# Graph network, four layers: GpSimd's counter row waits for the step rows instead of for the end of preparation

### What is the reference?

```python
edge_index = jnp.stack([src, dst])
h = jnp.maximum(_layernorm(x, axis=-1), 0.0)
x = x + _L0_gnn_ref(h, edge_weight, ...)      # feat[src]*w, segment_sum, dense 192->96
h = jnp.maximum(_layernorm(x, axis=-1), 0.0)
x = x + _L1_gnn_ref(h, edge_index, edge_attr_32, ...)   # relu(x[src] + edge_attr @ We + be), sum, 2 dense, batch norm
h = jnp.maximum(_layernorm(x, axis=-1), 0.0)
x = x + _L2_gnn_ref(h, src, dst, ...)         # softmax of relu(feat[src]) by destination, dense
h = jnp.maximum(_layernorm(x, axis=-1), 0.0)
x = x + _L3_gnn_ref(h, ..., edge_index)       # attention with segment max, exp, sum, tanh
```

### What does the change do?

GpSimd waits for a different semaphore ahead of the counter row. `s_dp` reaches 5 + 3·SCH (SCH is 13) with VectorE's last copy of the preparation (L1235); `s_rows` reaches 1 when VectorE has written the step rows (L1155), before the normalization. Nothing else is touched: the waits of the gathers behind it stay.

```diff
             pool.indirect_dma_start(o, None, t, bass.IndirectOffsetOnAxis(ap=ti[:, c:c + 1], axis=0))\
                 .then_inc(s_er, 16)
-            pool.wait_ge(s_dp, 5 + 3 * SCH)
+            pool.wait_ge(s_rows, 1)
             pool.iota(count, pattern=[[1, SW]], base=0, channel_multiplier=0, ...).then_inc(s_io, 1)
             for L in range(4):
                 ...
                 pool.wait_ge(tab_wr[L], 16 * CH if L < 3 else 16 * NB + 16)
```

### What does the profiler show before the change?

One profiled execution on the slowest core, in us unless ns is written; L12 is line 12 of the kernel. 1 busy time (PEld: TensorE's weight loads), 2 busy tenths in 40 slices (PEclk: granted clock), 3 DMA queues, 4 the chain that ended last, 5 costly groups with the idle time before them and its releaser, 6 DMA issues.

```text
span 8550.6 us, 180776 instructions
## 1 busy us (share of the span) xinstructions
PE 5583.6 (65%) x18593; PEld 4057.0 (47%) x18594; DVE 5253.9 (61%) x20462; ACT 1757.7 (21%) x7045; POOL 6028.9 (71%) x6313
## 2 busy tenths in 40 slices
PE   3777777677765565565625666666665777777775
PEld 2445454445644444444414544444443555555554
DVE  5555555655666666666675655555555766776777
ACT  1000000000322222222330111111112333333334
POOL 4777777777277777777607777777775777777775
PEclk6555555655555555555566666666665555555555
DMA  5434434443233333333312333333332333333332
GB/s 101 96 90 100 96 93 96 94 94 94 60 82 81 81 82 81 81 82 81 66 49 76 82 81 82 82 82 81 82 82 60 70 70 70 71 69 71 70 69 62
DMA packets 978043, 682.65 MB, mean 80 GB/s; under 512 B 749245, under 2 KB 849805, under 8 KB 977740
## 3 DMA queue, kind: packets, MB, share of 16 engines
q0 software_dynamic: 226320, 388.68, 20.7%
q10 hardware_dynamic: 579188, 256.12, 11.6%
q1 hardware_dynamic: 172232, 35.27, 2.3%
HBM read 564.29 MB, written 115.11 MB: 79 GB/s over the span
## 4 chain that ended last, share of the span: by engine, by line
POOL 54%; issue 27%; PE 6%; DVE 5%; DMA 4%; DVEq 2%; POOLq 1%; ACT 1%; SPq 0%; ACTq 0%
POOL gathered_rows L586 41%; POOL R L586 13%; PE PS L707 3%; DMA gathered_rows<-table,staged_index 2%; DMA R<-table,staged_index 2%; DVEq L1283 1%; DVEq L1275 1%; PE PS L695 0%; PE PS L662 0%; POOLq L584 0%; DVE R L1359 0%; PE PS L670 0%; DVE work L1295 0%; POOL R L566 0%; PE PS L671 0%
## 5 line engine op out<-in xcount | busy, mean ns | idle before, releaser
L586 POOL DMA_INDIRECT gathered_rows<-table,staged_index x4689 | 4467.4, 953 | 1814.9 <-issue 1393.9
L707 PE MATMUL PS<-gathered_rows,work 128*128 x6656 | 2083.7, 464 | 1315.8 <-DVE work L1295 576.9
L707 PEld LDWEIGHTS PS<-gathered_rows,work 128*128 128x128 f32 x6656 | 1573.4, 298 | 2105.9 <-issue 2081.7
L1318 DVE TENSOR_TENSOR R<-R,PS 128x96 f32 (+1 forms) x4992 | 1434.5, 287 | 1198.7 <-PE PS L707 1077.2
L586 POOL DMA_INDIRECT R<-table,staged_index x1563 | 1487.3, 952 | 524.0 <-issue 461.1
L707 PE MATMUL PS<-work 128*128 128x96 f32 x3328 | 1169.1, 475 | 801.5 <-ACT work L964 798.4
L762 PE MATMUL PS<-gathered_rows,work 128*128 128x98 f32 x3328 | 1175.8, 471 | 352.9 <-ACT gathered_rows L1087 208.7
L707 PEld LDWEIGHTS PS<-work 128*128 128x128 f32 x3328 | 834.3, 311 | 1136.5 <-ACT work L964 1093.4
L1295 DVE TENSOR_SCALAR work<-iota,dst_in_block 128x128 f32<-128x128 f32 x3328 | 998.3, 300 | 400.5 <-issue 390.4
L762 PEld LDWEIGHTS PS<-gathered_rows,work 128*128 128x128 f32 x3328 | 853.1, 317 | 509.9 <-ACT gathered_rows L1087 265.3
L1310 DVE TENSOR_TENSOR work<-gathered_rows,R 128x96 f32<-128x96 f32 x1664 | 435.6, 262 | 660.0 <-ACTq L905 656.1
(11 more groups left out here) (351 smaller groups left out, 3702.7 us busy)
## 6 DMA issues: line engine op xcount, KB each, us to landing
edge_products<-R ACTq DMA_DIRECT2D x416, 192.0 KB
R<-edge_products ACTq DMA_DIRECT2D x1664, 48.0 KB
gathered_rows<-table,staged_index POOLq DMA_INDIRECT x4689
R<-dst_rows_of_step ACTq DMA_DIRECT2D x208, 256.0 KB
R<-in_eaT ACTq DMA_DIRECT2D x416, 64.0 KB
R<-table,staged_index POOLq DMA_INDIRECT x1563
staged_index<-src_of_tile SPq DMA_DIRECT2D x588, 4.0 KB
table<-R SPq DMA_DIRECT2D x14, 672.0 KB, 4.3
```

The lines of the kernel that those rows point to most:

```text
L586: pool.indirect_dma_start(ering[L][:, k % SLOTS[L], 0:W], None, tab[L], bass.IndirectOffsetOnAxis(ap=ib[:, k % COLS:k % COLS + 1], axis=0) ...
L707: pe.matmul(PS[:, k % 4, 0:W], sel[:, k % 4, :], rhs, start=True, stop=True).then_inc(summed[L], 1)
L1318: dve.tensor_tensor(ab, ab, PS[:, k % 4, 0:W], ALU.add).then_inc(added, 1)
```

### What were the times without the change?

| | |
|---|---|
| median of 3 | 8556.44 us (8552.62 to 8560.64) |
| the profiled execution | 8552.48 us, span 8550.6 us |
| GpSimd busy | 6028.9 us (71%), x6313 |
| TensorE matmul busy | 5583.6 us (65%) |
| VectorE busy | 5253.9 us (61%) |
| chain that ended last | POOL 54%, issue 27%, PE 6%, DVE 5%, DMA 4% |
| of it, first three layers' and last layer's gathers (L586) | 41% + 13% |

### What happened to the run time?

The edit hardly moved the run time (-0.22%).

The changed kernel takes 8536.99 us (median of 20, 8530.86 to 8543.36) against 8557.67 us for the kernel before (median of 20, 8549.25 to 8564.04): 20.7 us less, ratio 0.9978 with an interval of 0.9971 to 0.9984. That interval is 14 to 25 us of 8557.67.

What follows compares the result with a forecast made beforehand. The prediction took GpSimd's gather issue to bound the kernel: gathers starting about 22 us earlier, less 2 or 3 us lost, move everything by about 19 us, 8556.4 − 19 = 8537 us, between 8528 and 8552.

Steps and rivals of the forecast that it cites:

- GpSimd sets the pace of the first layer, one gather per 1.25 us: First layer: GpSimd bounds the kernel, issuing a gather every 1.25 us and waiting for free slots only 2.4 us in all.
- The counter row written while GpSimd is idle, at no cost: Preparation: the counter row is written right after the 26 preparation gathers, while GpSimd would be idle anyway.
- The first gather 22 us earlier, between 20 and 26, with the table complete at about 122 us: First layer's start: gathers wait for the table alone, complete between 118.6 and 124.4 us, and start about 22 us earlier.
- 2 or 3 us lost to VectorE's preparation and the segment stores: Gathers of 122 to 142 us run against VectorE's preparation and ScalarE's segment-row stores, losing an estimated 2 or 3 us.
- their difference of 19: Whole kernel: the first layer, and all behind it, moves by about 19 us, from 8556.4 to 8537.
- The gather held beside the memset stays, at a later gather: First layer: the 9.31 us gather beside VectorE's 7.90 us memset stays, at a later gather.
- The ring of 32 slots takes the head start, with TensorE and VectorE starting near 165 us: First layer: some 27 tiles wait rather than 11; tile 32, due at about 173 us, hardly waits for a slot.
- The strongest way to the other side, early gathers and saturated stores holding each other up until the ring is full: Stores of 130 to 155 us stall GpSimd, memset some 10 us later, ring full before VectorE starts; gain eaten, 8560 us.

### Why was the prediction right?

The main cause of the measured gain: the first layer's gathers start when the table is written instead of after VectorE's last preparation copy, at 126.00 us instead of 144.39, and since GpSimd issues gathers one after the other for the whole layer and hardly waits for anything else, the layer and all behind it move by as much (last gather of the layer 18.4 us earlier, second layer 19.2 us, median total 20.7 us lower with an interval of 14 to 25). With the counter row early and the gathers held by the old condition the kernel took 8557.61 us against 8554.54 for the kernel before, no gain; with the gathers released at 135.67 us it took 8545.19, 9.3 us less for 8.7 us of head start.

Point by point:

- **GpSimd sets the pace of the first layer, one gather per 1.25 us.** Right. It waited 4.0 us for slots in the layer, 0.3 us at most at once. The Trainium skill's "GPSIMD Engine Reference", section Key points, says that indirect gathers can be issued by this engine only, so the work cannot go to another one; in this trace all 1,563 gathers of the layer are GpSimd's.
- **The counter row written while GpSimd is idle, at no cost.** This term was put at nothing, and it cost about 1.5 us. GpSimd was idle there, but VectorE was not: beside the counter row (1.54 us) a VectorE instruction of 128 x 14 took 1.74 us instead of 0.17, and the stores of the table were issued from 97.80 us instead of 96.34. All five kernels with the early counter row (the changed one and the four variants of it) show the 1.74 us. With the counter row early and the gathers held, the first gather came at 145.88 us, so the 1.5 us that the row had taken ahead of the gathers were not won.
- **The first gather 22 us earlier, between 20 and 26, with the table complete at about 122 us.** Mis-sized, and outside its bounds: it was 18.4 us. The first gather, released by the table's landing, started at 126.00, just behind the use of the readback (125.58): the table landed at the late end of what the rows of before allowed and not in the middle. The later preparation accounts for 1.2 us (readback) to 1.5 us (stores) of the 3.6 that were missing.
- **2 or 3 us lost to VectorE's preparation and the segment stores.** Too large. Gathers 0 to 16 took 21.55 us (126.00 to 147.55), where 16 times 1.25 are 20.0. The excess is at gathers beside single VectorE instructions, 1.66 us beside a tensor_scalar and 1.73 us beside a cast. By gather 32 only 0.6 us of it were left (49.05 us from gather 0 to 32, against 48.45 before), mostly because the gather beside the memset was held 8.47 us instead of 9.31, and at the last gather of the layer nothing (18.4 us ahead, as at the first). So the two estimates, 22 and 3, were both too large by about 3 us, and their difference of 19 was met by luck: 17.8 at gather 32, 18.4 at the layer's end, 19.2 at the second layer.
- **The gather held beside the memset stays, at a later gather.** Right: number 27 (counted from 0) instead of number 10. With the memset in 14 pieces no gather was held.
- **The ring of 32 slots takes the head start, with TensorE and VectorE starting near 165 us.** Right for the ring, and with little to spare; the start of the consumers was 169 us and not 165. With only 16 tiles allowed ahead in the first round, gather 16 waited 28.16 us and the kernel took 8561.85 us against 8554.54 for the kernel before, no gain. With the memset in 14 pieces, gather 32 waited 9.15 us for a slot. In the changed kernel gather 32 did not wait; it came at 175.05 and not at 173.
- **The strongest way to the other side, early gathers and saturated stores holding each other up until the ring is full.** It did not happen. The memset began at 160.96 us instead of 157.40, but with the counter row early and the gathers held by the old condition it began later still, at 163.42; so the 3.6 us are not laid to the early gathers. About 1.5 us of them are the preparation that ran later, the rest is not explained. GpSimd issued its gathers at the usual 1.25 us through the saturated stretch.

### What carries over to other kernels?

An engine that issues in order and sets the pace should meet no wait that belongs to a later consumer: look at its longest wait in the preparation, ask which of the instructions behind it need that condition, and release the others at their own. The gain is the distance to the next condition (here the table's landing), provided the buffers between can hold the work of that time; count the slots against it before hoping for more. And look at what the other engines do where the moved instruction now stands: here 1.54 us of work in GpSimd's idle time cost VectorE's preparation about as much.

### What did the runs show of the hardware that was not expected?

GpSimd can hold VectorE. A VectorE tensor_scalar of 128 x 14 f32 took 1.74 us beside GpSimd's counter row (an iota of 1.54 us) and ended as it did, at about 77.4 us; without the row beside it, it took 0.17 us.

VectorE can hold GpSimd too. In the first layer a single memset of 128 x 9408 f32 to 0.0 holds a gather until 0.9 us after its own end (8.47 us after the change, 9.31 us before), while with 14 memsets of 128 x 672 back to back (9.81 us) the gathers beside them took 0.94 us each. The size alone does not decide. The third layer has two memsets of 128 x 9408, the first to 1e-30 and the second to 0.0. Timeline of the changed kernel, 4455 to 4500 us:

```profile
4465.96 7.90 DVE L1322 MEMSET R<- 128x9408 f32 x1 [2.03 <-issue]
...
4472.58 0.95 POOL L586 DMA_INDIRECT gathered_rows<-table,staged_index  x1 [0.30 <-issue]
4473.83 0.95 POOL L586 DMA_INDIRECT gathered_rows<-table,staged_index  x1 [0.30 <-issue]
4475.08 9.48 POOL L586 DMA_INDIRECT gathered_rows<-table,staged_index  x1 [0.30 <-issue]
4475.77 7.90 DVE L1323 MEMSET R<- 128x9408 f32 x1 [1.91 <-issue]
```

All seven gathers that start beside the first memset take 0.95 us; the one beside the second takes 9.48 us, and in the kernel before it is the same (0.94 to 0.95 us, and 9.48 us). The two memsets start 9.81 us apart, as long as the 14 pieces took together, so the row of 7.90 us may be shorter than what a memset of this size really takes. Whether it is the value that decides, and why the pieces hold nothing, was not tried.

The Trainium skill's "GPSIMD Engine Reference", section Key points, tells of contention on shared SBUF interfaces with VectorE instructions in a 2-port mode or with two SBUF inputs. The gathers of 1.66 and 1.73 us, each beside a one-input VectorE instruction, and the tensor_scalar of 1.74 us may be of the first kind, though no row shows the mode. The memset has no input, so by that sentence it too would have to be in such a mode, and one memset that holds a gather beside another that does not leaves this open.

Thirteen more instructions in VectorE's program ahead of the last layer's loop went with a second stop in each round of that loop and a last layer 38 us longer (2099 against 2061 us). The cause was not isolated. Where an edit lengthens an engine's program, its effect on a stage is therefore to be read from the trace of that stage and not from the total.
